# A perceiver block: expert biases added first by a full-height product, the value weight multiplied unturned, key rows in two passes

### Which function is being tuned?

```python
def reference(x, ctx_1024, ...):
    # 1. cross attention, x: 2 x 512 x 512, ctx: 2 x 8192 x 512
    h = _lin(_layernorm(x), hW, hb);  c = _lin(ctx_1024, cW, cb)
    q, k, v = _lin(h, qW, qb), _lin(c, kW, kb), _lin(c, vW, vb)
    attn = softmax(einsum('bqf,bkf->bqk', q, k) * scale)
    x = x + _lin(einsum('bqk,bkf->bqf', attn, v) + q, oW, ob)
    # 2. state space layer (FFT convolution) with a gate
    xz = _layernorm(x, g, b) @ in_w.T + in_b
    y = _ssm_scan(xz[..., :512], ...) * silu(xz[..., 512:])
    x = x + clip(y @ out_w.T + out_b + residual, -10, 10)
    # 3. one of eight experts for each token
    xt = _layernorm(x).reshape(-1, 512)
    onehot = one_hot(argmax(softmax(xt @ gate_w + gate_b)), 8)
    y_all = einsum('td,edh->eth', xt, expert_w) + expert_b[:, None, :]
    return x + einsum('te,eth->th', onehot, y_all)
```

### What was edited?

Four parts.

- The bias of an expert was added by a matmul over 16 partitions (8 experts, rounded part and rest) as the last of a group. Now both operands have 128 partitions, zero below the 16, and the product opens the group's bank.
- The bias's split moves from behind the routing to before the logits arrive, and the choice of the first eight groups' rows with it.
- Value weight by combined weight, then by output weight, becomes value weight (as loaded, split in place of the turned one) by turned output weight, then by combined weight. The results are stored block by block, and the products that use them read the moving operand in four blocks of 128 columns.
- The key bias's rounded part and its rest become the two columns of one stationary operand; the two result rows are added afterwards..

```diff
-             + tiles("q_to_ctx")[2:] + tiles("q1", "qc0", "vWT", "qc1")
-             + tiles("ctx_to_v", "oWT") + ["key_row.0", "key_row.1", "x_bias", "key_bias"] + tiles("ctx_to_x", "qo0")
+             + tiles("q_to_ctx")[2:] + tiles("q1", "qc0", "oWT", "qc1")
+             + ["key_row.0", "key_row.1", "x_bias"] + tiles("v_to_x") + ["key_bias"] + tiles("ctx_to_x", "qo0")
...
+            def product_in_blocks(dst, lhs, k, rhs):
+                for t in range(T):
+                    for a, c in PASSES:
+                        last = nc.tensor.matmul(dst[:].rearrange("p (j q) -> p j q", q=P), lhs[:, a, t, k * P:(k + 1) * P],
+                                                rhs[:, c, :, t * P:(t + 1) * P], start=(t == 0 and (a, c) == PASSES[0]),
+                                                stop=(t == T - 1 and (a, c) == PASSES[-1]))
+                return last
...
-                pe.wait_ge(in_v, 16)
-                transposes("vWT.#", yT)
+                pe.wait_ge(in_stage[0], LANDED["oW"])
+                transposes("oWT.#", stage[0])
                 kept_split_of("q1")
                 products("qc1.#", hlB, hlF)
-                evacuated_from("vWT.3")
-                products("ctx_to_v.#", hlC, hlE)
-                pe.wait_ge(in_stage[0], LANDED["oW"])
-                transposes("oWT.#", stage[0])
...
-                        for a, c in PASSES:
-                            last = nc.tensor.matmul(dst[0:2, :], kbias_hl[:, a, t, :], (hlA, hlF)[n][:, c, t, :],
+                        for c in range(2):
+                            last = nc.tensor.matmul(dst[0:2, :], kbias_hl[:, t, :], (hlA, hlF)[n][:, c, t, :],
...
+                kept_split_of("vW")
+                for k in range(T):
+                    product(open_bank(f"v_to_x.{k}")[:], hlB, k, hlC).then_inc(filled, 1)
                 evacuated_from("key_row.1")
                 dst = open_bank("key_bias")
...
-                products("ctx_to_x.#", hlB, hlC)
+                evacuated_from("v_to_x.3")
+                for k in range(T):
+                    product_in_blocks(open_bank(f"ctx_to_x.{k}"), hlE, k, hlB).then_inc(filled, 1)
...
-                    product(open_bank(f"x_attn.{k}@{b}")[:], hlA, k, ctx_to_x).then_inc(filled, 1)
+                    product_in_blocks(open_bank(f"x_attn.{k}@{b}"), hlA, k, ctx_to_x).then_inc(filled, 1)
...
+                pe.wait_ge(bias_ready, 1)
+                pe.wait_ge(selected_ready, 1)
+                add_bias(0)
                 turn_tokens(0)
...
+            def add_bias(g):
+                nc.tensor.matmul(open_bank(f"mix.{g}")[:], selected[:, g:g + 1].to_broadcast([P, P]), eb_all, start=True, stop=False)
...
+                if g > 0:
+                    add_bias(g)
...
-                nc.tensor.matmul(dst[:], selected[:, g:g + 1].to_broadcast([2 * E, P]), eb_hl, start=False, stop=True).then_inc(filled, 1)
+                last.then_inc(filled, 1)
...
-                round_jobs("vWT.#", hlC)
-                round_jobs("ctx_to_v.#", hlB)
                 round_jobs("oWT.#", hlC)
-                round_jobs("ctx_to_x.#", ctx_to_x)
+                filled_by(act, "qc1.3")
+                act.wait_ge(in_v, 16)
+                for k in range(T):
+                    nc.scalar.activation(hlB[:, 0, k, :], yT[:, k, :], ACT.Copy).then_inc(kept_hi, 1)
+                round_rows("v_to_x.#", hlB)
+                round_rows("ctx_to_x.#", ctx_to_x)
...
                 link(nc.vector.tensor_tensor(hit_value, of_expert(gbB[:]), hit_value, ALU.subtract))
+                split_expert_bias()
                 filled_by(dve, "logit_columns")
...
                 route()
-                split_expert_bias()
...
+                nc.gpsimd.tensor_scalar(eb_all.rearrange("p (a q) -> p a q", q=P), lanes.unsqueeze(1).to_broadcast([P, T, P]),
+                                        0.0, None, ALU.mult).then_inc(bias_zeroed, 1)
+                nc.gpsimd.tensor_scalar(selected[:], lanes[:, 0:16], 0.0, None, ALU.mult).then_inc(bias_zeroed, 1)
```

More of the change, by code:

```diff
@@ L109 @@
 EVAC = {name: k + 1 for k, name in enumerate(EVACUATED)}
-ROUNDED_KINDS = ("xT0", "xT1", "qWT", "x_to_q", "kWT", "q_to_ctx", "qc0", "vWT", "ctx_to_v", "oWT", "ctx_to_x",
+ROUNDED_KINDS = ("xT0", "xT1", "qWT", "x_to_q", "kWT", "q_to_ctx", "qc0", "oWT", "v_to_x", "ctx_to_x",
                  "pooledT", "inT0", "inT1", "outT", "normT", "kernT", "turned")
@@ L117 @@
 SPLIT = {name: T * n for n, name in enumerate(SPLITS)}
-KEPT = {name: T * n for n, name in enumerate(["hW", "q0", "q1"])}
+KEPT = {name: T * n for n, name in enumerate(["hW", "q0", "q1", "vW"])}
 ROWS = {name: 2 * n + 1 for n, name in enumerate(["x0", "x1", "norm@0", "norm@1"])}
@@ L154, in build @@
         vbias_hl = sb("vbias_hl", [P, 2, T], F32R)
-        kbias_hl = sb("kbias_hl", [P, 2, T, 2], F32R)
+        kbias_hl = sb("kbias_hl", [P, T, 2], F32R)
         probsT_all = sb("probsT", [P, 2, 2, T, P], F32R)
@@ L187, in build @@
         numbered = dft[:, 1, 0, 2 * P:3 * P].rearrange("p (i g) -> p i g", g=2 * E)
-        eb_hl = dft[0:2 * E, 1, 1, :]
+        eb_all = dft[:, 1, 1, :]
+        eb_hl = eb_all[0:2 * E]
         eb, eb_lo = probs[0][0:2 * E, :], h[0][0:2 * E, :]
@@ L241, in build @@
         chosen_expert = sb("chosen_expert", [P, SPARE], I32)
-        selected = sb("selected", [2 * E, 16], F32R)
+        selected = sb("selected", [P, 16], F32R)
         dtv = sb("dtv", [P, T])
@@ L265, in build @@
         weight_hi, weight_lo, bias_ready, selected_ready = sem("weight_hi"), sem("weight_lo"), sem("bias_ready"), sem("selected_ready")
+        bias_zeroed = sem("bias_zeroed")
         gathered, scattered = ([sem(f"{n}{k}") for k in range(ROWS_KEPT)] for n in ("gathered", "scattered"))
@@ L590, in _ @@
             sp.dma_start(uT[:], matrix(in_w[0:D])).then_inc(in_k, 16)
-            sp.wait_ge(filled, JOB["vWT.3"] + 1)
-            sp.wait_ge(vbias_ready, 1)
-            sp.dma_start(yT[:], matrix(in_w[D:2 * D])).then_inc(in_v, 16)
             sp.wait_ge(filled, JOB["oWT.3"] + 1)
             load("chunk0@0", ctx_rows[0])
+            sp.wait_ge(vbias_ready, 1)
+            sp.wait_ge(kept_split, KEPT["vW"] + T)
+            sp.dma_start(yT[:], matrix(in_w[D:2 * D])).then_inc(in_v, 16)
             sp.wait_ge(inbias_ready, 1)
@@ L754, in prepare @@
                     for t in range(T):
-                        for a, c in PASSES:
-                            last = nc.tensor.matmul(dst[0:2, :], kbias_hl[:, a, t, :], (hlA, hlF)[n][:, c, t, :],
-                                                    start=(t == 0 and (a, c) == PASSES[0]),
-                                                    stop=(t == T - 1 and (a, c) == PASSES[-1]))
+                        for c in range(2):
+                            last = nc.tensor.matmul(dst[0:2, :], kbias_hl[:, t, :], (hlA, hlF)[n][:, c, t, :],
+                                                    start=(t == 0 and c == 0), stop=(t == T - 1 and c == 1))
                     last.then_inc(filled, 1)
@@ L1066, in turn_tokens @@
                 last.then_inc(filled, 1)
+            def add_bias(g):
+                nc.tensor.matmul(open_bank(f"mix.{g}")[:], selected[:, g:g + 1].to_broadcast([P, P]), eb_all, start=True, stop=False)
             def mix(g):
-                dst = open_bank(f"mix.{g}")
+                if g == E:
+                    pe.wait_ge(selected_ready, 2)
+                if g > 0:
+                    add_bias(g)
+                dst = bank_of(f"mix.{g}")
                 if g < EARLY:
@@ L1078, in mix @@
                     for a, c in PASSES:
-                        nc.tensor.matmul(dst[:], tokens_hl[g % 2][:, a, t, :], weights[:, c, t, :],
-                                         start=(t == 0 and (a, c) == PASSES[0]), stop=False)
+                        last = nc.tensor.matmul(dst[:], tokens_hl[g % 2][:, a, t, :], weights[:, c, t, :], start=False,
+                                                stop=(t == T - 1 and (a, c) == PASSES[-1]))
                     if g == 0 and t == 0:
                         turn_tokens(1)
-                if g == 0:
-                    pe.wait_ge(bias_ready, 1)
-                    pe.wait_ge(selected_ready, 1)
-                nc.tensor.matmul(dst[:], selected[:, g:g + 1].to_broadcast([2 * E, P]), eb_hl, start=False, stop=True).then_inc(filled, 1)
+                last.then_inc(filled, 1)
             prepare()
@@ L1632, in prepare @@
                 link(folded_bias(kbias[:], uT, probs[1], 4))
[L1633 to L1638, removed]
+                link(nc.vector.tensor_copy(kbias_hl[:, :, 0], kbias[:]))
+                nc.vector.tensor_tensor(kbias_hl[:, :, 1], kbias[:], kbias_hl[:, :, 0].bitcast(F32), ALU.subtract
+                                        ).then_inc(kbias_ready, 1)
                 keep_and_split("q1", lambda k: queries(1, k), qT[1], hlF)
@@ L1644, in prepare @@
                 lo_jobs("qc0.#", hlD)
-                lo_jobs("vWT.#", hlC)
```

(19 more changed lines are left out.)

### What did one profiled run look like?

One profiled execution on the slowest core, in us unless ns is written; L12 is line 12 of the kernel. 1 busy time (PEld: TensorE's weight loads), 2 busy tenths in 40 slices (PEclk: granted clock), 3 DMA queues, 4 the chain that ended last, 5 costly groups with the idle time before them and its releaser, 6 DMA issues.

```text
span 1107.9 us, 16408 instructions
## 1 busy us (share of the span) xinstructions
PE 1076.7 (97%) x4897; PEld 870.3 (79%) x4897; DVE 845.9 (76%) x1787; ACT 535.5 (48%) x1145; POOL 526.1 (47%) x583
## 2 busy tenths in 40 slices
PE   8999999999999999999999999999999999998698
PEld 6887877778888888888788888888888888886475
DVE  6863597889888888888767777777777657798694
ACT  5221165556555555544574444444444443457362
POOL 2442254445444544421276656665766542327343
PEclk9999999999999999999999999999999999999699
DMA  8221478978777777432368768776876552015992
GB/s 299 86 77 38 77 176 206 211 180 209 191 186 181 200 186 185 140 103 77 78 137 200 198 178 203 183 195 168 213 193 172 172 159 77 1 48 190 339 390 80
DMA packets 199398, 182.26 MB, mean 165 GB/s; under 512 B 17920, under 2 KB 144928, under 8 KB 199346
## 3 DMA queue, kind: packets, MB, share of 16 engines
q1 hardware_dynamic: 178706, 140.21, 49.9%
q10 hardware_dynamic: 17280, 31.46, 8.1%
q0 software_dynamic: 3360, 9.97, 2.5%
HBM read 141.73 MB, written 41.68 MB: 166 GB/s over the span
## 4 chain that ended last, share of the span: by engine, by line
PE 81%; DVE 8%; issue 5%; POOL 3%; DMA 1%; ACT 1%; SPq 0%; POOLq 0%; ACTq 0%; DVEq 0%
PE bank L657 41%; PE bank L812 28%; PE bank L1079 4%; PE bank L665 1%; PE bank L912 1%; PE bank L721 1%; POOL hl_C L2162 1%; POOL hl_A L2155 1%; PE bank L1065 1%; DMA spectra<-in_ctx_dram 1%; PE bank L1025 1%; PE bank L1086 1%; DVE probs L390 1%; POOL hl_B L2162 1%; POOL hl_F L2155 1%
## 5 line engine op out<-in xcount | busy, mean ns | idle before, releaser
L1229 ACT ACTIVATE probs<-bank,nbias 128x512 f32<-128x512 f32 x128 | 88.2, 689 | 243.9 <-DVE nbias L1730 243.8
L812 PE MATMUL bank<-hl_F,probsT 128*128 128x512 f32 x768 | 190.4, 397 | 0.5 <-issue 0.3
L812 PE MATMUL bank<-hl_A,probsT 128*128 128x512 f32 x768 | 190.4, 396 | 0.0
L657 PE MATMUL bank<-hl_B,hl_D 128*128 128x512 f32 x768 | 185.6, 391 | 1.8 <-POOL hl_B L2162 1.8
L657 PE MATMUL bank<-hl_C,hl_D 128*128 128x512 f32 x768 | 185.4, 390 | 0.8 <-POOL hl_C L2162 0.8
L1725 DVE TENSOR_REDUCE mx<-bank 128x1 f32<-128x512 f32 x128 | 88.0, 687 | 122.9 <-PE bank L657 122.9
L812 PEld LDWEIGHTS bank<-hl_F,probsT 128*128 128x128 f32 x768 | 144.1, 188 | 35.3 <-issue 0.7
L812 PEld LDWEIGHTS bank<-hl_A,probsT 128*128 128x128 f32 x768 | 144.1, 188 | 34.3 <-POOL hl_A L2155 0.2
L657 PEld LDWEIGHTS bank<-hl_B,hl_D 128*128 128x128 f32 x768 | 143.7, 188 | 34.0 <-issue 3.1
L657 PEld LDWEIGHTS bank<-hl_C,hl_D 128*128 128x128 f32 x768 | 144.1, 188 | 32.6 <-issue 1.2
L2155 POOL TENSOR_TENSOR hl_F<-stage,hl_F 128x512 fp32r<-128x512 f32 x64 | 84.0, 1312 | 162.9 <-ACT hl_F L1194 162.9
(11 more groups left out here) (459 smaller groups left out, 1832.6 us busy)
## 6 DMA issues: line engine op xcount, KB each, us to landing
p_rows<-probs ACTq DMA_DIRECT2D x120, 256.0 KB, 3.4
stage<-in_ctx_dram SPq DMA_DIRECT2D x112, 256.0 KB, 3.2
spectra<-in_ctx_dram SPq DMA_DIRECT2D x64, 256.0 KB, 6.2
xb<-in_ctx_dram SPq DMA_DIRECT2D x64, 256.0 KB, 5.9
resid<-p_rows SPq DMA_DIRECT2D x240, 64.0 KB, 2.0
h<-p_rows SPq DMA_DIRECT2D x120, 64.0 KB, 2.5
obB<-p_rows SPq DMA_DIRECT2D x120, 64.0 KB, 2.0
stage<-in_L_ffn_expert_w_dram SPq DMA_DIRECT2D x6, 1024.0 KB, 5.9
```

Source lines behind the costliest of these rows:

```text
L657: last = nc.tensor.matmul(dst, lhs[:, a, t, k * P:(k + 1) * P], rhs[:, c, t, :], start=(t == 0 and (a, c) == PASSES[0]), stop=(t == T - 1 ...
L812: last = nc.tensor.matmul(obank[u % 2][:], probsT[u % 2][:, a, j, :], nat[b][par][:, c, j, :], start=(j == 0 and (a, c) == PASSES[0]), sto ...
L1229: nc.scalar.activation(dst, src, ACT.Exp, bias=nbias[:, q:q + 1], scale=SCALE, accum_out=rsum[:, q:q + 1]).then_inc(probs_ready, 1)
```

### How long did it take before?

| | |
|---|---|
| median of 3 runs | 1111.47 us (1111.42 to 1113.61) |
| profiled execution | 1109.74 us, span 1107.9 us |
| mean granted TensorE clock | 0.991 |
| TensorE products (PE) | busy 1076.7 us, 97% |
| VectorE (DVE) | busy 845.9 us, 76% |
| ScalarE (ACT) | busy 535.5 us, 48% |
| GpSimd (POOL) | busy 526.1 us, 47% |
| chain that ended last | PE 81%, DVE 8%, issue 5%, POOL 3% |

### Faster or slower?

The edit hardly moved the run time (-0.38%).

| | before | after |
|---|---|---|
| median of 21 runs each | 1111.2 us | 1106.7 us |
| lowest to highest | 1107.65 to 1114.0 us | 1102.59 to 1113.02 us |
| ratio | | 0.9962 (95% interval 0.9951 to 0.9972) |
| profiled execution | 1109.74 us | 1108.95 us, span 1107.1 us |
| mean granted TensorE clock | 0.991 | 0.987 |

The kernel became faster by about 4.2 us (0.38% of 1111.2). The profiled execution of the change is one of its longer ones, 2 us over its median; it shows well where the rest of the forecast 7.6 us went.

The account below looks back on a forecast made before the run. TensorE was taken to bound both the preparation and the experts' stage; 2.5 + 4.8 + 0.4 - 0.3 + 0.2 = 7.6 us, from 1111.5 to 1103.9 us, range 1101.5 to 1107.0.

Parts of the forecast that it names:

- Preparation: Preparation: 16 transposes (1.75 us) go, key rows save 1.85 us, some 0.8 us wait is given back; 2.5 us counted.
- Products that read their moving operand in four blocks: Strongest way to slower: 144 products reading four separate blocks run at half rate, adding 33 us; held unlikely.
- A group of 3.48 us instead of 3.82: Experts' stage: each group 0.34 us less, some 4.8 us over the 14 after the first, 0.4 more at the end.
- VectorE limits this little: Experts' stage: VectorE needs 3.73 us a group for nine groups, but has about two microseconds of lead; 0.3 us off.
- The sooner bias split: Experts' stage, its start: gives almost nothing, 0.2 us, as the first tokens' transposes wait for their gather.

### Why was the prediction right in direction, and 3 us too hopeful?

Forecast were 1103.9 us and a gain of 7.6; measured were 1106.7 us and a gain of 4.2 (ratio 0.9962).

**The main cause, stated outright.** The change gives about 2.7 us in the preparation, which reach the end, and shortens each of the experts' groups on TensorE by 0.34 us, which would be 5.2 us; only about 1.5 us of those 5.2 arrive. TensorE's shorter groups take away the small gaps that VectorE had, VectorE then runs its two-operand subtractions without a pause, and while a block of four of these runs, GpSimd often cannot get an indirect gather or scatter issued: 2.7 to 3.3 us for an issue that otherwise takes 1.0. Gathers come late and TensorE waits. With those subtractions replaced by instructions of the same length that read one SBUF tile, the issues took 0.98 to 1.01 us from 1053 us on, TensorE waited for nothing behind the first groups, and the kernel took 1103.43 us against 1111.92 before (ratio 0.9933, interval 0.9917 to 0.995): 7.4 us by the ratio, about the forecast gain and some 3 us more than the change itself.

**Preparation, forecast 2.5 us: right.** Sixteen transposes (1.75 us) and a third of the key rows (5.56 to 3.71 us) went, and one wait of 0.83 us came, where 0.8 was forecast: 2.8 us in sum. In the traces the stretch from the transposes that begin at 71.41 us before and at 72.44 after to the end of the second weight step (116.73, 115.07) went from 45.3 to 42.6 us, 2.7 less. With the narrow bias put back and all else of the change kept, the kernel was 2.9 us faster than before (ratio 0.9974, interval 0.996 to 0.9988, which is 1.3 to 4.4 us), so no loss of it on the way is seen.

**Products that read their moving operand in four blocks, named as the strongest way to slower (33 us): no price.** 48 of them took 11.18 us, 48 plain ones 11.12.

**A group of 3.48 us instead of 3.82: right to the hundredth.** The bias product fell from 0.42 to 0.24 us, and the four transposes behind it from 0.59 to 0.44. In the trace of before the weight loads (PEld) stand idle for 0.36 us ahead of the load for the 16-partition product and for 0.24 us behind it:

```profile
1060.49 0.18 PEld L1086 LDWEIGHTS bank<-dft,selected 16*128 16x128 f32 x1 [0.36 <-issue]
1060.92 0.42 PEld L1065 LDWEIGHTS bank<-ident,resid 128*128 128x128 f32 x4 [0.24 <-issue]
```

With 128 partitions the trace has neither gap. The Trainium skill's page TensorEngine Tiling (Array Packing), section Key Properties, says that a change of the tiling mode drains TensorE; whether going from 128 to 16 partitions is such a change no run here shows, but these 0.36 and 0.24 us would fit it.

**"VectorE limits this little", 0.3 us taken off: this term failed.** The prediction counted VectorE's 3.73 us a group against TensorE's 3.48 and found that it had lead enough to lose. That was right: VectorE is at 3.60, and behind the first group TensorE's only wait in the stage is one for a gather. What was not counted is who needs VectorE's gaps, and that cost some 3 us instead of 0.3 (ratio 0.9962 against 0.9933 with one-operand instructions). In the profiled execution of the change:

- GpSimd had six issues in a row of 2.69 to 3.32 us, from 1065.8 to 1086.5 us. It must make two for most groups, a scatter and a gather, and got one through per VectorE round of 3.60. The two rhythms lock: a slow issue ended 0.87 us after a block of subtractions, the next one followed 0.30 us later, and by then the next block had begun, 1.12 us after the end of the last.
- TensorE waited 2.7 us for the gather of one group (1083.84 to 1086.51).
- That group then took 5.11 us (1086.51 to 1091.62) instead of 3.48, because the granted clock was at 0.57 after the wait: 1.6 us more.
- The first group's last nine products took 3.60 us against 2.54 before, at a granted clock of 0.66 in 1046 to 1050 us against 0.82: 1.1 us more. Why the clock rose later is not settled: with the wide bias alone on the old preparation they took 3.76 us, with one-operand instructions in place of the subtractions 2.46, each in one execution.

Together 5.4 us, which is the whole gain of the stage in that execution: 58.9 us against 58.6 before, and 53.1 with one-operand instructions on VectorE. That is one of the longer executions; over all of them about 1.5 us of the stage's gain are left (4.2 less 2.7). With the wide bias alone on the old preparation the kernel gained 2.3 us (ratio 0.9979, interval 0.9966 to 0.9993), with three issues over 3 us in its profile, though the wait behind them was only 0.7 us there and the later clock cost 1.2. The two halves measured apart, 0.9974 and 0.9979, give 0.9953 together; the change has 0.9962, within their intervals.

The Trainium skill's page SBUF — State Buffer, section Who interferes with whom, says that a VectorE instruction with two SBUF inputs contends with a GpSimd instruction that reads SBUF. The traces agree: an indirect transfer takes its row numbers from SBUF, and its issue took up to 3.3 us beside two-operand subtractions and 1.0 beside one-operand instructions. That it is this read that waits was not isolated.

**The sooner bias split, forecast 0.2 us: right.** Before, the first weight product waited 1.67 us behind the first transposes, as VectorE was still splitting the bias (1042.63 + 0.74 = 1043.37 us); after, it waited 1.50, 0.17 less. From the first gather's row numbers to the first weight product it took 8.8 us before (1035.32 to 1044.11) and 8.5 after (1034.58 to 1043.04), but in the three other kernels measured, which split sooner too, 8.7 to 9.6, so this stretch alone would not show it.

**Left open.** Not every issue beside two-operand instructions is slow. In the kernel before many took 1.0 to 1.1 us in the midst of such a block, and none took over 1.5 between 1053 and 1086 us. There an issue that began 0.07 us into a block took 1.48 us (1062.92, the block at 1062.85), while the six long issues of the change began 0.04 to 0.66 us into theirs and stayed out to its end. What lets one slip in between two VectorE instructions was not isolated; shown are the dense VectorE of 4.00 us in 4 in which the long issues occur, and that they vanish with the second operand.

### What carries over to other kernels?

Before an engine is made faster, ask which third engine lived in the gaps that it leaves on the second. Where GpSimd issues indirect transfers that the critical engine will need, look in the timeline for the length of these issues beside VectorE's instructions with two SBUF operands, and leave them a gap, or gather further ahead. A product over a few partitions amid full ones costs its neighbours too: zeros up to the full height were cheaper (0.24 us, and 0.15 less for the transposes behind it).

### What did the runs show of the hardware that was not expected?

- An indirect issue on GpSimd took 0.93 to 1.03 us undisturbed (the first two of the experts' stage 1.24 and 1.38) and up to 3.3 us beside dense two-operand VectorE instructions; a VectorE of the same density with one SBUF operand did not disturb it. The nine issues of 2.69 us and more ended 0.86 to 0.88 us after the end of a block of four two-operand instructions.
- In the profile of the change, at the start of the attention over the second batch, a VectorE subtraction of 128x1 elements took 3.13 us beside GpSimd instructions (at most 1.13 in the same stretch of the kernel before), and TensorE's first weighing product of that attention then started 16.3 us after the first score product instead of 15.0. With the narrow bias (15.1) and with one-operand instructions (15.1) the same code did not lose this, so it is put down to that execution; its cause stays open.
